# The gated two-layer kernel: one broadcast transfer in place of two, later waits for the softmax sums, and three small subtractions on another engine

## The chip, the cores and the metric

The kernel runs on one core of one Trainium2 chip. The core has a matrix engine (TensorE, "PE" in the profile, with weight loads "PEld"), a vector engine (VectorE, "DVE"), an activation engine (ScalarE, "ACT"), GpSimd ("POOL") and SyncE ("SP"), which here issues every DMA. The engines run side by side, each works through its own instructions in order, and they wait for each other on semaphores. The metric is device time in microseconds (us). Three runs of the kernel took 3362.52, 3364.63 and 3368.56 us, a median of 3364.63.

## The reference

Four residual steps on `x` (32 images x 100 rows x 256): cross-attention and a mixture of experts (layer 0), cross-attention and a quantised feed-forward (layer 1). The change lies in the attention of layer 1:

```python
q_hk = (hidden_q @ Wq.T).reshape(Bv, Sv, H, K)
q_big = jnp.einsum('bshk,hkq->bshq', q_hk, w_kc_q)
q_big = _apply_rope(q_big, sin_q[None, :, None, :], cos_q[None, :, None, :])
kv_r = _apply_rope(kv_c, sin_k[None], cos_k[None])
q_r = jnp.einsum('bshq,hqr->bhsr', q_big, W_qr)
k_r = jnp.einsum('bld,hdr->bhlr', kv_r, W_kr)
scores = jnp.einsum('bhsr,bhlr->bhsl', q_r, k_r)
attn = jax.nn.softmax(scores, axis=-1)
ctx_c = jnp.einsum('bhsl,bld->bhsd', attn, kv_r)
ctx_lat = jnp.einsum('bhsd,hkd->bhsk', ctx_c, w_kc_kv)
return ctx_lat.transpose(0, 2, 1, 3).reshape(Bv, Sv, H * K) @ Wo.T
```

There are 16 heads, 100 query rows and 1444 keys of 64 channels for each image. The softmax subtracts each row's maximum and divides by the row's sum of exponentials.

## The kernel before

The phases follow one another: loads, layer 0's attention, its experts, a weight phase, layer 1's attention (`phase_l1_attention`, L838) and the feed-forward (L1695). Only the attention of layer 1 is changed.

**Groups, images, chunks.** It takes the 32 images in eight groups of four (`G = 4`, `NG = 8`). A group begins with a head (16 steps, one for each attention head), which makes the queries of the four images and the row maxima of the first one's first chunk. Then come the images j = 0 to 3; each has two chunks c = 0 and 1 of 800 query columns (eight heads), and each chunk has 12 key tiles in six pairs q = 0 to 5. I call a chunk by image and chunk: (0,1) is the second chunk of the first image of a group. A pair has two slots; slots 0 to 11 of an image are chunk 0, slots 12 to 23 chunk 1.

**A pair.** PE makes scores for two key tiles (L1628 to L1632), ACT takes the exponentials (L1471), PE multiplies them with the values (L1644), POOL adds the two exponential tiles (`add_pair`, L1187), and DVE adds that to the chunk's running sum `acc` (`add_sums`, L1291 and L1294), one pair later.

**Row maxima of the next chunks.** Beside this, in most slots, PE makes two or three further score tiles in three banks `c_m_ps` (`maxima_unit`, L1539), and DVE reduces each (`reduce_unit`, L1267). PE may refill a bank only when DVE has reduced it, so a DVE that stands still soon stops PE. At certain units DVE also makes `mneg` (L1271), and SP carries these to the row `mrow` (`load_combined`, L1020): steps 0 to 3 are for the next image, 4 to 6 for the current one.

**Denominators.** When a chunk is over, PE sums `acc` over partitions (`sums`), ACT copies the result to `oden`, and SP brings it to 100 partitions (`fold_denominators`, L999). DVE takes the reciprocals (`invert`, L1273), SP writes them to DRAM (`write_inverses`, L1003) and reads them back, each row repeated over 64 partitions (`spread_inverses`, L1007), and DVE multiplies (`normalise`, L1277, tile `ct`). In the group loop `invert` stands at the end of pair q = 2 of the following chunk and `normalise` at the end of q = 5. SP is one queue: a transfer that waits holds up all behind it.

**Keys.** The next image's keys are kept as a rounded part `k1` and a remainder `k2`. POOL makes the remainders in three pieces (`low_keys`, L1163), one in each of the pairs q = 3, 4 and 5 of chunk 1; in a group's head DVE does the same job (`split_keys`, L1252). ACT copies each piece to the other partitions (L1432).

Of the kernel before, what the change touches and what calls it, by code (L numbers as in the profile page):

```python
# [14 lines left out]
LK, DL = 1444, 64  # L15
# [822 lines left out]
def phase_l1_attention(nc, outer, sem, io, m):  # L838
# [16 lines left out]
    with ExitStack() as ctx:  # L855
# [121 lines left out]
        with nc.Block() as block:  # L977
            @block.sync
            def _(sp):
# [27 lines left out]
                def spread_inverses(ch):  # L1007
                    sp.wait_ge(rdb_row, 16 * (ch + 1))
                    sp.wait_ge(ct_ready, PRIMED + ch)
                    for i in range(2):  # L1010
                        sp.dma_start(rdb[i * DL:(i + 1) * DL, :], io["den"][i * HALFQ:(i + 1) * HALFQ].partition_broadcast(DL)).then_inc(rdb_loaded, 16)
# [45 lines left out]
                def group(it, more):  # L1057
                    for j in range(G):
# [3 lines left out]
                        if j > 0:  # L1062
                            fold_denominators(b * CH - 1)
                        if j > 0:
                            write_inverses(b * CH - 1)
                        load_combined(it, j, 6)
                        if j > 0:
                            spread_inverses(b * CH - 1)
# [14 lines left out]
                        write_inverses(b * CH)  # L1083
                        if j + 1 < G:
                            load_combined(it, j + 1, 2)
                        spread_inverses(b * CH)
                        if j + 1 < G:
                            load_combined(it, j + 1, 3)
# [38 lines left out]
            def _(g):  # L1127
# [35 lines left out]
                def low_keys(b, j, k):  # L1163
                    cols = slice(k * 4 * KP, (k + 1) * 4 * KP)
                    g.wait_ge(k1_hi, PRIMED + b * 6 + k + 1)
                    g.sem_inc(m.carrier, 1)
                    g.tensor_tensor(k2[j % 2][0:DL, cols], kd[:, cols], k1[j % 2][0:DL, cols].bitcast(F32), ALU.subtract).then_inc(k1_ready, 1)

# [20 lines left out]
                def group(it, more):  # L1189
                    for u, j, c, q in pairs():  # L1190
# [11 lines left out]
                        if j + 1 < G and c == 1 and q >= 3:  # L1202
                            low_keys(b + 1, j + 1, q - 3)
# [24 lines left out]
            def _(v):  # L1228
# [48 lines left out]
                def normalise(ch, c):  # L1277
                    v.wait_ge(rdb_loaded, 32 * (ch + 1))
                    v.tensor_tensor(ct[:, c, :], onum[:], rdb[:], ALU.mult).then_inc(ct_ready, 1)
# [55 lines left out]
                def group(it, more):  # L1335
                    for u, j, c, q in pairs():
# [17 lines left out]
                        if (j, c) != (0, 0) and q == 2:  # L1354
                            invert(ch - 1)
                        if (j, c) != (0, 0) and q == 5:
                            normalise(ch - 1, 1 - c)
                        if more and (j, c, q) == (G - 1, 0, 4):
# [766 lines left out]
```

## Time and profile before

| | |
|---|---|
| median of three runs | 3364.63 us |
| the profiled execution | 3362.52 us |
| its span, first to last instruction | 3360.6 us |
| PE busy | 2867.2 us (85%) |
| DVE busy | 2437.6 us (73%) |
| POOL busy | 1773.9 us (53%) |
| ACT busy | 1485.8 us (44%) |
| mean granted TensorE clock | 0.935 of 2.4 GHz |

An engine's busy time sums its instructions. "Idle before" tells how long an engine stood still just ahead of an instruction, and the releaser is what ended that. All eight groups show the same pattern at the same places.

### The profile page before, as it was taken

To read this page: it belongs to the slowest core of one execution; us is meant where nothing else is said; L and a number is where in the kernel's file an instruction comes from. 1 tells how busy PE (TensorE), PEld (TensorE's weight loads), DVE (VectorE), ACT (ScalarE), POOL (GpSimd) and SP (SyncE) were. 2 spreads that over 40 slices of the span, in tenths; PEclk is the share of its full clock that TensorE was granted. 3 is DMA by queue.
4 is the path that set the end of the run, shared out by engine and by line. 5 is a ranking of instruction groups with operands and counts; after the bars stand their busy time and mean duration, and the time that the engine had idled before them with its cause. 6 is when DMAs were issued, how large, how long until landed. Compare 5 with 4: busy or idle time off the path is not lost. (4 is left out here: it accounts for less than half of the span.)

```text
span 3360.6 us, 61691 instructions
## 1 busy us (share of the span) xinstructions
PE 2867.2 (85%) x18352; PEld 1927.7 (57%) x18352; DVE 2437.6 (73%) x4098; ACT 1485.8 (44%) x3074; POOL 1773.9 (53%) x1268
## 2 busy tenths in 40 slices
PE   5999979999788998998998898899899899887345
PEld 4777769999554554564565555455456456554123
DVE  6877755444487787787777778778778777776887
ACT  2333322222155545545545545554554554544456
POOL 0000022222266766757676676776675667664566
PEclk9988879999799999999999999999999999998566
DMA  4000010000300100100000000000000000010100
GB/s 110 0 0 0 0 47 10 10 7 8 79 11 16 25 12 18 23 11 21 18 16 17 20 21 14 19 22 12 19 22 12 20 18 16 11 47 21 57 13 24
DMA packets 130244, 71.05 MB, mean 21 GB/s; under 512 B 83582, under 2 KB 124510, under 8 KB 129880
## 3 DMA queue, kind: packets, MB, share of 16 engines
q1 hardware_dynamic: 129944, 67.45, 8.1%
q8 instruction: 139, 2.28, 0.3%
q14 instruction: 161, 1.32, 0.1%
HBM read 56.95 MB, written 10.04 MB: 20 GB/s over the span
## 5 line engine op out<-in xcount | busy, mean ns | idle before, releaser
L1187 POOL TENSOR_TENSOR c_psum<-c_p 120x800 f32<-120x800 f32 (+1 forms) x384 | 752.5, 1963 | 487.4 <-ACT c_p L1471 277.7
L1471 ACT ACTIVATE c_p<-c_s_ps 120x400 f32<-120x400 f32 (+1 forms) x1536 | 657.2, 507 | 499.8 <-PE c_s_ps L1632 463.1
L1267 DVE TENSOR_REDUCE c_mpart<-c_m_ps 128x1 f32<-128x484 f32 x1080 | 655.8, 652 | 158.5 <-PE c_m_ps L1539 157.0
L1644 PE MATMUL c_o_ps<-c_p,c_val 120*64 120x400 f32 (+1 forms) x3072 | 609.7, 519 | 22.6 <-ACT c_onum L1438 11.4
L1539 PE MATMUL c_m_ps<-c_kmax,c_q 64*128 64x484 f32 x1080 | 324.8, 459 | 116.7 <-DVE c_mpart L1267 112.9
L1294 DVE TENSOR_TENSOR c_acc<-c_acc,c_psum 120x800 f32<-120x800 f32 x256 | 348.7, 1362 | 65.2 <-POOL c_psum L1187 63.1
L1178 POOL TENSOR_TENSOR l_rr<-c_psum,l_rr 96x400 f32<-96x400 f32 x256 | 260.8, 1040 | 192.3 <-DVE l_rr L1316 192.2
L1644 PEld LDWEIGHTS c_o_ps<-c_p,c_val 120*64 120x64 f32 (+1 forms) x3072 | 189.2, 137 | 276.0 <-issue 163.7
L1539 PEld LDWEIGHTS c_m_ps<-c_kmax,c_q 64*128 64x128 f32 x1080 | 144.6, 189 | 341.1 <-DVE c_mpart L1267 273.8
L1575 PE MATMUL c_s_ps<-c_xt,l_a 128*96 128x400 f32 x1536 | 311.2, 352 | 10.6 <-DVE l_rr L1316 8.1
L1628 PE MATMUL c_s_ps<-c_q,c_k 64*120 64x400 f32 (+1 forms) x1536 | 311.6, 369 | 2.6 <-ACT c_p L1471 2.6
L1630 PE MATMUL c_s_ps<-c_q,c_k 64*120 64x400 f32 (+1 forms) x1536 | 295.1, 349 | 0.0
L1632 PE MATMUL c_s_ps<-c_q,c_k 64*120 64x400 f32 (+1 forms) x1536 | 295.0, 348 | 0.0
L1575 PEld LDWEIGHTS c_s_ps<-c_xt,l_a 128*96 128x96 f32 x1536 | 240.4, 162 | 90.3 <-issue 36.2
L528 POOL TENSOR_TENSOR b_act_lo<-b_act,b_act_hi 128x400 fp32r<-128x400 f32 x88 | 91.9, 1049 | 293.6 <-ACT b_act_hi L672 293.6
L1413 ACT ACTIVATE c_q<-c_o_ps 64x400 fp32r<-64x400 f32 x256 | 127.8, 499 | 248.6 <-PE c_o_ps L1565 243.8
L717 PE MATMUL b_gu_ps<-b_xt,l_a 128*128 128x400 f32 x1056 | 213.1, 354 | 7.8 <-DVE b_gated L563 7.7
L717 PEld LDWEIGHTS b_gu_ps<-b_xt,l_a 128*128 128x128 f32 x1056 | 195.6, 194 | 11.9 <-DVE b_gated L563 11.8
L1628 PEld LDWEIGHTS c_s_ps<-c_q,c_k 64*120 64x120 f32 (+1 forms) x1536 | 160.9, 184 | 61.6 <-issue 31.5
L1630 PEld LDWEIGHTS c_s_ps<-c_q,c_k 64*120 64x120 f32 (+1 forms) x1536 | 166.0, 184 | 5.7
L1632 PEld LDWEIGHTS c_s_ps<-c_q,c_k 64*120 64x120 f32 (+1 forms) x1536 | 165.8, 184 | 1.2
L1316 DVE TENSOR_TENSOR c_psum<-c_s_ps,c_qcos 96x800 f32<-96x800 f32 x128 | 125.7, 982 | 19.1 <-PE c_s_ps L1575 17.1
(252 smaller groups left out, 5021.9 us busy)
## 6 DMA issues: line engine op xcount, KB each, us to landing
c_rdb<-l_denominators SPq DMA_DIRECT2D x128, 100.0 KB, 2.7
c_kv<-in_ctx SPq DMA_DIRECT2D x32, 360.0 KB
c_mrow<-c_mneg SPq DMA_DIRECT2D x288, 0.5 KB, 2.0
x_rows<-in_x SPq DMA_DIRECT2D x4, 800.0 KB
x_spill<-x_rows SPq DMA_DIRECT2D x8, 400.0 KB
l_xa<-x_spill SPq DMA_DIRECT2D x8, 400.0 KB
c_xr<-x_spill SPq DMA_DIRECT2D x32, 100.0 KB
x_spill<-c_xr SPq DMA_DIRECT2D x32, 100.0 KB
```

The costliest lines, as they stand in the source:

```text
L717: mm = pe.matmul(gu_ps[:, t % 2, j, 0:T], w[wi][:, k, t * 128:(t + 1) * 128], xt[x][:, k, :], start=(i == 0 and k == 0), stop=(i == 2 and ...
L1178: g.tensor_tensor(rot[:, i % 4, a, :], psum[0:HALF, i % 2, a * T:(a + 1) * T], rs[:, i % 2, (1 - a) * T:(2 - a) * T], ALU.add).then_inc(ro ...
L1187: g.tensor_tensor(psum[0:k, u % 2, :], p[0:k, 2 * u % 4, :], p[0:k, (2 * u + 1) % 4, :], ALU.add).then_inc(psum_ready, 1)
L1267: v.tensor_reduce(mpart[:, t, bank:bank + 1], m_ps[:, bank, 0:4 * KP], AX.X, ALU.max, negate=True).then_inc(mpart_ready, 1)
L1294: v.tensor_tensor(acc[0:k, :], acc[0:k, :], psum[0:k, q % 2, :], ALU.add).then_inc(acc_ready, 1)
L1471: a.activation(p[0:k, w % 4, i * HALFQ:(i + 1) * HALFQ], s_ps[0:k, (2 * w + i) % 4, 0:HALFQ], ACT.Exp).then_inc(exp_ready, 1)
L1539: pe.matmul(m_ps[:, bank, 0:4 * KP], q1[rows, j, q], kmax[rows, bank // 2 if half == 0 else bank - 1, :], start=True, stop=True).then_inc( ...
L1575: mm = pe.matmul(wide_banks(i)[0:HALF, a, 0:T], m.a[w][:, k, HEADS[i], a * HALF:(a + 1) * HALF], xt[x][:, k, :], start=(q == 0 and k == 0) ...
L1628: pe.matmul(bank[i][0:k], k1[j % 2][side[i], keys], q1[side[i], j, q[i]], start=False, stop=False, skip_group_check=True)
L1630: pe.matmul(bank[i][0:k], k2[j % 2][side[i], keys], q1[side[i], j, q[i]], start=False, stop=False, skip_group_check=True)
L1632: pe.matmul(bank[i][0:k], k1[j % 2][side[i], keys], q2[side[i], j, c, :], start=False, stop=True, skip_group_check=True).then_inc(s_ready, 1)
L1644: mm = pe.matmul(o_ps[i * DL:(i + 1) * DL, 0:HALFQ], val[0:k, j % 2, r, :], p[0:k, w % 4, i * HALFQ:(i + 1) * HALFQ], start=(r == 0), stop ...
```

## The change

One DMA over 128 partitions takes the place of the two over 64 each, and `normalise` waits for 16 instead of 32 increments a chunk. On SP, `write_inverses` now stands behind `load_combined` 6 (chunk 0) or 2 and 3 (chunk 1). `invert` moves from q = 2 to q = 3. The three subtractions of `low_keys` move from POOL to DVE, behind `invert` and `normalise` of the same pairs.

```diff
@@ spread_inverses (SP)
-                    for i in range(2):
-                        sp.dma_start(rdb[i * DL:(i + 1) * DL, :], io["den"][i * HALFQ:(i + 1) * HALFQ].partition_broadcast(DL)).then_inc(rdb_loaded, 16)
+                    sp.dma_start(rdb[:], io["den"].rearrange("(i n) -> i n", i=2).unsqueeze(1).broadcast_to((2, DL, HALFQ))).then_inc(rdb_loaded, 16)
@@ group (SP)
                         if j > 0:
                             fold_denominators(b * CH - 1)
+                        load_combined(it, j, 6)
                         if j > 0:
                             write_inverses(b * CH - 1)
-                        load_combined(it, j, 6)
-                        if j > 0:
                             spread_inverses(b * CH - 1)
...
                         fold_denominators(b * CH)
-                        write_inverses(b * CH)
                         if j + 1 < G:
                             load_combined(it, j + 1, 2)
+                            load_combined(it, j + 1, 3)
+                        write_inverses(b * CH)
                         spread_inverses(b * CH)
-                        if j + 1 < G:
-                            load_combined(it, j + 1, 3)
@@ low_keys (POOL)
-                def low_keys(b, j, k):
-                    cols = slice(k * 4 * KP, (k + 1) * 4 * KP)
-                    g.wait_ge(k1_hi, PRIMED + b * 6 + k + 1)
-                    g.sem_inc(m.carrier, 1)
-                    g.tensor_tensor(k2[j % 2][0:DL, cols], kd[:, cols], k1[j % 2][0:DL, cols].bitcast(F32), ALU.subtract).then_inc(k1_ready, 1)
...
-                        if j + 1 < G and c == 1 and q >= 3:
-                            low_keys(b + 1, j + 1, q - 3)
@@ normalise, group (DVE)
-                    v.wait_ge(rdb_loaded, 32 * (ch + 1))
+                    v.wait_ge(rdb_loaded, 16 * (ch + 1))
...
-                        if (j, c) != (0, 0) and q == 2:
+                        if (j, c) != (0, 0) and q == 3:
                             invert(ch - 1)
                         if (j, c) != (0, 0) and q == 5:
                             normalise(ch - 1, 1 - c)
+                        if j + 1 < G and c == 1 and q >= 3:
+                            split_keys(it * G + j + 1, j + 1, [q - 3])
```

SP's instructions in chunk (0,1), in a row; `c_mrow<-c_mneg` are the transfers of `load_combined`, `c_rdb<-l_denominators` is `spread_inverses`. Before:

```order
79 L1001 DMA c_den<-c_oden 100x1x8
80 L1005 DMA l_denominators<-c_rden 100x8
81 L1021 REGISTER_ALU
82 L1017 DMA c_mrow<-c_mneg 1x128x1 x2
83 L1008 ISA
84 L1011 DMA c_rdb<-l_denominators 64x400 x2
85 L1021 REGISTER_ALU
86 L1017 DMA c_mrow<-c_mneg 1x32x1
87 L1017 DMA c_mrow<-c_mneg 1x96x1
```

and now:

```order
79 L1001 DMA c_den<-c_oden 100x1x8
80 L1020 REGISTER_ALU
81 L1016 DMA c_mrow<-c_mneg 1x128x1 x2
82 L1020 REGISTER_ALU
83 L1016 DMA c_mrow<-c_mneg 1x32x1
84 L1016 DMA c_mrow<-c_mneg 1x96x1
85 L1005 DMA l_denominators<-c_rden 100x8
86 L1008 ISA
87 L1010 DMA c_rdb<-l_denominators 128x1x400
```

The write of the inverses went from ahead of the four `mrow` transfers to behind them, and the two spreads of 64 partitions became one.

DVE's instructions in the same chunk, pairs q = 2 and 3; `c_rden<-c_den` is `invert`, `c_mpart<-c_m_ps` the reductions. Before:

```order
532 L1275 RECIPROCAL c_rden<-c_den 100x8
533 L1266 REGISTER_ALU
534 L1267 TENSOR_REDUCE c_mpart<-c_m_ps 128x1
535 L1266 REGISTER_ALU
536 L1267 TENSOR_REDUCE c_mpart<-c_m_ps 128x1
537 L1288 REGISTER_ALU
538 L1293 ISA
539 L1294 TENSOR_TENSOR c_acc<-c_acc,c_psum 120x800
540 L1266 REGISTER_ALU
541 L1267 TENSOR_REDUCE c_mpart<-c_m_ps 128x1
542 L1266 REGISTER_ALU
543 L1267 TENSOR_REDUCE c_mpart<-c_m_ps 128x1
```

and now:

```order
532 L1256 TENSOR_REDUCE c_mpart<-c_m_ps 128x1
533 L1255 REGISTER_ALU
534 L1256 TENSOR_REDUCE c_mpart<-c_m_ps 128x1
535 L1277 REGISTER_ALU
536 L1282 ISA
537 L1283 TENSOR_TENSOR c_acc<-c_acc,c_psum 120x800
538 L1255 REGISTER_ALU
539 L1256 TENSOR_REDUCE c_mpart<-c_m_ps 128x1
540 L1255 REGISTER_ALU
541 L1256 TENSOR_REDUCE c_mpart<-c_m_ps 128x1
542 L1263 REGISTER_ALU
543 L1264 RECIPROCAL c_rden<-c_den 100x8
```

`invert` moved behind four reductions and one running sum; in the new kernel the first `split_keys` follows it at once.

## Rows read from the trace of the kernel before

**Rows 1.** The page's first part: busy time of each engine.

```profile
PE 2867.2 (85%) x18352; PEld 1927.7 (57%) x18352; DVE 2437.6 (73%) x4098; ACT 1485.8 (44%) x3074; POOL 1773.9 (53%) x1268
```

**Rows 2.** Waits: engine, tile, line <- releaser: us in total, times, longest.

```profile
PE c_m_ps L1539 <- DVE c_mpart L1267: 112.9, 99, 3.4
...
DVE c_rden L1275 <- DMA c_den<-c_oden: 52.1, 24, 3.8
...
ACT c_k L1432 <- POOL c_k L1167: 23.2, 30, 1.4
```

**Rows 3.** Timeline, DVE, one group: start us, us, instruction [idle before <-releaser].

```profile
1550.47 0.20 DVE L1275 RECIPROCAL c_rden<-c_den 100x8 f32<-100x8 f32 x1 [3.79 <-DMA c_den<-c_oden]
...
1578.49 0.20 DVE L1275 RECIPROCAL c_rden<-c_den 100x8 f32<-100x8 f32 x1 [1.00 <-DMA c_den<-c_oden]
...
1609.07 0.20 DVE L1275 RECIPROCAL c_rden<-c_den 100x8 f32<-100x8 f32 x1 [1.62 <-DMA c_den<-c_oden]
```

**Rows 4.** Timeline, PE, the same group.

```profile
1551.86 0.77 PE L1539 MATMUL c_m_ps<-c_kmax,c_q 64*128 64x484 f32 x1 [3.41 <-DVE c_mpart L1267]
...
1612.42 1.05 PE L1539 MATMUL c_m_ps<-c_kmax,c_q 64*128 64x484 f32 x3 [0.97 <-DVE c_mpart L1267]
```

**Rows 5.** Windows: stretch, PE, PEld, DVE, ACT, POOL busy, clock, DMA share, GB/s.

```profile
1552.00:1557.00 5.00, 5.00 (x21) 3.09 (x23) 4.05 (x7) 3.01 (x6) 0.88 (x1) 0.50 0.00 0
```

**Rows 6.** Sources L1257 and L1167: durations in ns, min/median/max, of the subtraction.

```profile
L1257 DVE TENSOR_TENSOR c_k<-c_kd,c_k x24: 644/646/1180, 950.0 to 2861.9; 64x484 fp32r<-64x484 f32 x24
...
L1167 POOL TENSOR_TENSOR c_k<-c_kd,c_k x72: 1194/1944/1983, 1003.9 to 3038.5; 64x484 fp32r<-64x484 f32 x72
```

**Rows 7.** The page's sixth part: the spread, KB of one, us to landing.

```profile
c_rdb<-l_denominators SPq DMA_DIRECT2D x128, 100.0 KB, 2.7
```

**Rows 8.** Windows in the fold, the write and the spread (columns as rows 5).

```profile
1704.84:1704.96 0.12, 0.12 (x2) 0.08 (x1) 0.12 (x1) 0.00 (x0) 0.12 (x1) 1.00 0.24 17
1713.08:1713.14 0.06, 0.06 (x2) 0.06 (x3) 0.04 (x1) 0.00 (x0) 0.06 (x1) 1.00 0.59 32
1738.40:1739.00 0.60, 0.60 (x6) 0.05 (x2) 0.60 (x1) 0.00 (x0) 0.60 (x2) 1.00 0.32 115
...
1738.40:1740.40 2.00, 2.00 (x13) 1.25 (x10) 2.00 (x3) 1.07 (x3) 2.00 (x3) 1.00 0.40 102
```

**Rows 9.** Timeline, SP: issues of mrow, write and spread.

```profile
1556.26 1.16 SPq L1017 DMA_DIRECT2D c_mrow<-c_mneg  x2
...
1712.29 0.29 SPq L1005 DMA_DIRECT2D l_denominators<-c_rden  x1
1713.57 1.12 SPq L1011 DMA_DIRECT2D c_rdb<-l_denominators  x2
...
1735.96 0.28 SPq L1005 DMA_DIRECT2D l_denominators<-c_rden  x1
```

**Rows 10.** Timeline, DVE: last step ahead of the chain's write, then `normalise`.

```profile
1560.59 0.16 DVE L1271 TENSOR_REDUCE c_mneg<-c_mpart 128x1 fp32r<-128x3 f32 x1
...
1565.07 0.56 DVE L1279 TENSOR_TENSOR c_ct<-c_onum,c_rdb 128x400 f32<-128x400 f32 x1
...
1614.90 0.16 DVE L1271 TENSOR_REDUCE c_mneg<-c_mpart 128x1 fp32r<-128x3 f32 x1
...
1622.01 0.58 DVE L1279 TENSOR_TENSOR c_ct<-c_onum,c_rdb 128x400 f32<-128x400 f32 x1
...
1641.30 0.65 DVE L1250 CAST c_kmax<-c_m_ps 64x484 fp32r<-64x484 f32 x1 [1.58 <-ACT c_kmax L1421]
...
1648.31 0.92 DVE L1279 TENSOR_TENSOR c_ct<-c_onum,c_rdb 128x400 f32<-128x400 f32 x1
...
1667.02 0.16 DVE L1271 TENSOR_REDUCE c_mneg<-c_mpart 128x1 fp32r<-128x3 f32 x1
...
1675.94 0.56 DVE L1279 TENSOR_TENSOR c_ct<-c_onum,c_rdb 128x400 f32<-128x400 f32 x1
...
1742.72 1.07 DVE L1279 TENSOR_TENSOR c_ct<-c_onum,c_rdb 128x400 f32<-128x400 f32 x1
```

## The prediction, made before the changed kernel ran

> **What bounds the kernel now.** I read four views: the engines' busy shares, the list of waits, the timelines of DVE, PE and SP through one group of layer 1's attention, and short windows inside single transfers. PE is the fullest engine at 85% [rows 1], so a saving or a loss counts as far as it changes PE's idle time or clock. DVE is PE's main partner: PE stood still 112.9 us, in 99 places, because DVE had not yet reduced a bank of maxima [rows 2]. DVE itself waited 52.1 us, 24 times, for the folded denominators ahead of `invert`: three times a group, 3.79, 1.00 and 1.62 us [rows 2, 3]. The trace ties the two together: after DVE's 3.79 us PE stands 3.41 us, after the 1.62 us PE stands 0.97 us [rows 4]. Behind the longest stop the granted clock reads 0.50 (1.2 GHz) for 5 us, with PE busy throughout [rows 5]. A stop of DVE in a chunk with maxima thus reaches PE less some 0.4 us, and one of 3.4 us costs clock as well.
>
> All sums below are for one group, times eight. They are made against the profiled execution, 3362.52 us (span 3360.6), which is 2.1 us under the median of 3364.63.
>
> **`invert` one pair later.** Four reductions and a running sum now stand between the old place of the reciprocal and the new one, about as much work as the longest wait of 3.79 us (some 2.4 us of reductions and 1 us or more of sum, and the fold's transfer runs beside them). The three waits go: 6.4 us of DVE a group. PE gets back 3.41 in (0,1), about 1.0 in (1,0), 0.97 in (1,1). What is late next is the other end of the chain, `normalise`.
>
> **Subtractions from POOL to DVE.** There are 72, nine a group. On POOL one takes 1.94 us in the middle, on DVE 0.65, up to 1.18 [rows 6]. POOL is only 53% busy [rows 1], so its relief alone is worth nothing; ACT's 23.2 us of waiting for the pieces [rows 2], 2.9 a group, goes, and I count 1.0 of it (bounds 0 and 2.9) because PE can run ahead. DVE gains 9 x 0.65 = 5.9 us a group (up to 10.6). In (0,1) DVE waits anyway at `normalise`, as worked out below, and this covers them; in (1,1) one piece costs PE 0.65, and in (2,1) I charge 0.6 in all. Without that cover each piece would cost its 0.65.
>
> **The order on SP.** The write must now wait for the last `mrow` step of the chunk. In (0,1), (1,1) and (2,1) that step follows DVE's `mneg` by two transfers, 1.16 us [rows 9], the write by 0.1, and the write needs 1.28 us until the spread may be issued (1713.57 - 1712.29 [rows 9]). What queues behind the spread on SP is the store of the rows, the key load and the next `mrow` steps; their users are half an image away, and I charge nothing.
>
> **One spread for two.** This is the step on which the sign hangs. The operands of the two old transfers each begin with a dimension of 64; the source of the new one is 2 x 64 x 400, outermost 2. The trace shows how the outermost dimension shares a transfer out. The fold, whose source has four rows (`oden[0:128:32]`), holds a flat share of 0.24 of 16 engines, so four; the write with 100 rows reaches 0.59, so about ten; the spread, with others beside it, averages 0.40 over its length and moves 102 GB/s [rows 8]. Four of 16 and ten of 16 are the largest numbers up to 16 that divide 4 and 100. For 2 and 128 that is two engines. The Trainium skill, "DMA: Bandwidth & Descriptors", sections "Why a DMA increments its semaphore by 16 and not by 1" and "Rules for kernel authors", says the same: a transfer started from SP uses the largest count up to 16 that divides the slowest dimension of both sides, and a leading broadcast dimension confines it. By its figure of about 27 GiB/s an engine, 64 rows of 1600 bytes would take an estimated 3.5 us.
>
> The price here: in the window 1738.40 to 1739.00 the transfer moves 115 GB/s at a share of 0.32, so 115 / (0.32 x 16) = 22 GB/s an engine, 72 ns for 1600 bytes. Over its whole length it is 102 / (0.40 x 16) = 16 GB/s, 100 ns. Two engines with 64 packets each need 4.6 us (6.4 by the slower price), in place of four packets an engine, 0.3 us, inside the 2.7 us to landing [rows 7]. So landing takes 2.4 + 4.6 = 7.0 us; the lower end is today's 2.7 plus the second issue's 0.57, 3.3 us, the upper 8.8. I take 7.0, from the window with least beside it.
>
> **Where `normalise` then stands.** From the end of `mneg` (or of the reciprocal) the data is there after 0.1 + 1.2 + 0.1 + 1.3 + 7.0 = 9.7 us, or 8.4 us where no `mrow` step is in the way. DVE comes there by itself as follows [rows 10]:
> - (0,1): 1565.07 - 1560.75 = 4.3, with one subtraction 5.0. Wait 4.7, PE 4.3; minus 3.41 returned: +0.9. The clock falls here before and after.
> - (1,0): nearly even (I set 0), with the 1.0 returned: -1.0.
> - (1,1): 1622.01 - 1615.06 = 6.95, with one subtraction 7.6. Wait 2.1, PE 1.7; minus 0.97, plus 0.65: +1.4.
> - (2,0): `invert` now follows the rounding of the keys, which ends at 1641.95; data at 1650.5, DVE at 1648.31. Wait 2.2, PE about 1.9: +1.9.
> - (2,1): 1675.94 - 1667.18 = 8.8, with two subtractions 10.1: no wait, +0.6 for the subtractions.
> - head: write at 1735.96 [rows 9], data 8.3 us later at 1744.2, DVE at 1742.72: wait 1.5, PE +1.1.
> - (3,0) and (3,1): no row above; I set +0.5 together (bounds 0 and 2).
>
> The sum is 0.9 - 1.0 + 1.4 + 1.9 + 0.6 + 1.1 + 0.5 = 5.4, less 1.0 for ACT, 4.4 a group and 35 us in all. The last chunk's chain stands bare at the end of the phase: + 7.0 - 3.3 = 3.7. That gives 3362.5 + 39 = 3401, or 3403 on the median's footing; I say 3402.
>
> With the skill's estimate of 3.5 us in place of 4.6 each wait would be 1.1 us shorter, the group near zero, and the time some 3366.
>
> **The rivals.**
> - *The spread still uses all engines.* For it: the destination has 128 partitions, and total bytes are the same. Against it: the shares of 0.24 and 0.59. Then landing is 3.3 us, the chain takes 6.0 us, `normalise` in (0,1) waits 1.0, others never. PE gets 3.41 - 0.6 + 1.0 + 0.97 - 0.65 - 0.6 + 1.0 = 5.1 a group, 41 in all: 3324 on the median's footing. It decides from the point at which landing is under about 5.7 us.
> - *Two engines, but PE has slack for the waits.* For it: DVE is idle 27% of the time, and PE runs ahead of DVE by a pair in places. Against it: 3.79 gave 3.41. If each new wait reaches PE with 1.5 us less rather than 0.4, five terms shrink by 1.1: -0.1 less 1.0 a group, so -9 plus 3.7: about 3359.
> - *Two engines, slower packets.* At 100 ns landing is 8.8; 1.8 us more in seven places, 12.6 a group, 101 in all: 3503. Against it: the slow price comes from many engines reading at once. Waits of over 3.4 us in more places would also bring the half clock of [rows 5].
> - *The order on SP hurts by itself*, whatever the transfer: in (0,1) the write goes out some 11 us later than before (1562.0 against 1550.7). Its price is in the first rival's 0.6 only.
>
> **Chances.** Forecast 0.58 (own range 3380 to 3440), all engines 0.12, slack in PE 0.18, slower packets 0.12. A difference under 0.2%, 6.7 us, is what a measurement of this kernel can hardly tell from none. The slack case is split between faster (0.08) and same (0.10). Faster 0.20, same 0.10, slower 0.70. The range reaches from 3340 to 3465: it leaves out the first rival and the far part of the third.
>
> **What would show it.** The spread's row reads 200 KB with about 7 us to landing (3.3 if I am wrong), and the DMA share within it about 0.12. `invert` waits for nothing. `normalise` (new line L1268) shows idle time ended by the spread: about 4.7 us in (0,1), 2 in (1,1) and (2,0), 1.5 in the head, some 90 us over the run. PE's wait for the maxima stays at 110 us or grows. The subtraction's row on DVE has 96 instructions near 0.65 to 1.2 us, POOL's busy time falls by 72 times 1.2 to 1.9 us. The forecast is wrong if landing is short of 6 us, or if the waits of `normalise` come without idle time of PE.

## The result, and the profile after

| | before | after |
|---|---|---|
| median | 3364.18 us | 3499.6 us |
| the profiled execution | 3362.52 | 3511.37 |
| its span | 3360.6 | 3509.6 |
| mean granted clock | 0.935 | 0.911 |

The ratio is 1.0384, with a 95% interval of 1.0343 to 1.0424: the change costs some 129 us. I had forecast 3402 with a range up to 3465. The direction was right, the size far too small, and the time lies outside the range. The median in the table is that of four executions of after, one of which, at 4833.27 us with a clock of 0.723, was in a slow state and is left out of the ratio; the other three have a median of 3496.22 us.

The changed kernel, first part of the page (against [rows 1]) and the lines of the fifth and sixth part on the spread ([rows 7]):

```profile
PE 2942.7 (84%) x18344; PEld 1971.0 (56%) x18352; DVE 2449.7 (70%) x4170; ACT 1488.0 (42%) x3074; POOL 1640.1 (47%) x1196
...
L1268 DVE TENSOR_TENSOR c_ct<-c_onum,c_rdb 128x400 f32<-128x400 f32 x64 | 37.4, 585 | 153.4 <-DMA c_rdb<-l_denominators 153.3
...
c_rdb<-l_denominators SPq DMA_DIRECT2D x64, 200.0 KB
```

PE has no more work than before and is yet busy for 75 us longer; 153.3 us of `normalise`'s idle time are ended by the spread, where it was 1.8 before. The waits of the changed kernel (engine, tile, line <- releaser: us, times, longest), to be read against [rows 2]:

```profile
PE c_m_ps L1530 <- DVE c_mpart L1256: 170.3, 142, 5.5
DVE c_ct L1268 <- DMA c_rdb<-l_denominators: 153.3, 63, 5.7
ACT c_k L1423 <- DVE c_k L1246: 125.7, 48, 5.9
ACT c_onum L1429 <- DVE c_ct L1268: 103.4, 31, 4.5
```

The 52.1 us in which DVE waited for the fold have shrunk to 4.8. In their place stands one three times as large at `normalise`, and ACT waits behind it, twice: for the key pieces that DVE makes after `normalise`, and to be allowed to drain the next sums.

One such wait in full: the timelines of SP, DVE, PE and ACT of the changed kernel in chunk (0,1) of the third group.

```profile
1596.12 0.20 DVE L1264 RECIPROCAL c_rden<-c_den 100x8 f32<-100x8 f32 x1 [0.61 <-DMA c_den<-c_oden]
...
1598.42 4.94 SPq L1016 DMA_DIRECT2D c_mrow<-c_mneg  x4
1603.41 0.52 SPq L1005 DMA_DIRECT2D l_denominators<-c_rden  x1
1604.91 0.58 SPq L1010 DMA_DIRECT2D c_rdb<-l_denominators  x1
...
1612.13 0.58 DVE L1268 TENSOR_TENSOR c_ct<-c_onum,c_rdb 128x400 f32<-128x400 f32 x1 [5.27 <-DMA c_rdb<-l_denominators]
...
1613.90 0.85 PE L1530 MATMUL c_m_ps<-c_kmax,c_q 64*128 64x484 f32 x2 [5.02 <-DVE c_mpart L1256]
...
1613.68 0.60 ACT L1423 ACTIVATE c_k<-c_k 64x484 fp32r<-64x484 f32 x1 [5.45 <-DVE c_k L1246]
```

The reciprocal ran at 1596.12, but the write goes out only at 1603.41, behind four row transfers. The spread goes out at 1604.91 and DVE starts 7.2 us later; over the run it is 7.15 to 8.4 us wherever DVE waits (forecast 7.0). Three engines stand at once. Two windows inside the wait and behind it (columns as [rows 5]):

```profile
1609.50:1610.50 1.00, 0.00 (x0) 0.00 (x0) 0.00 (x0) 0.00 (x0) 0.00 (x0) 1.00 0.13 48
...
1612.00:1617.00 5.00, 3.10 (x16) 2.72 (x16) 4.57 (x8) 2.30 (x5) 1.17 (x1) 0.50 0.04 5
```

In the first no compute engine does anything; a DMA share of 0.13 is two engines of 16, at 24 GB/s each. In the second PE works at the half clock.

**Where the 129 us are.** Seven whole groups of layer 1's attention hold the same 11118 matmuls in every kernel. The windows of before, of after, and of three kernels that come below (two spreads restored; VectorE held; only `invert` moved), each in its own fence:

```profile
973.80:2884.30 1910.50, 1726.98 (x11118) 1034.57 (x11116) 1476.43 (x2115) 956.61 (x2085) 1306.45 (x910) 0.98 0.08 18
```

```profile
985.00:3017.30 2032.30, 1786.33 (x11118) 1064.20 (x11116) 1487.21 (x2179) 959.30 (x2085) 1187.21 (x847) 0.95 0.09 17
```

```profile
972.00:2881.40 1909.40, 1730.23 (x11118) 1030.31 (x11116) 1508.74 (x2178) 955.98 (x2085) 1205.39 (x847) 0.98 0.08 18
```

```profile
978.00:2959.20 1981.20, 1757.18 (x11118) 1041.08 (x11116) 1582.01 (x2276) 956.61 (x2085) 1189.23 (x847) 0.97 0.07 17
```

```profile
972.00:2849.40 1877.40, 1715.71 (x11118) 1027.71 (x11116) 1488.36 (x2116) 956.11 (x2085) 1300.96 (x910) 0.98 0.08 18
```

The first number behind the stretch is its length, the second PE's busy time; the difference is PE's idle time. Before to after the stretch grows by 121.8 us, of which PE's idle time (183.5 to 246.0) makes 62.5. The other 59.3 are the same matmuls taking longer, with the clock at 0.95 in place of 0.98. So about half of the loss is PE working at a slower clock. As a cross-check, an estimate: a mean of 0.98 stands for some 76 us at the half clock in this stretch, 0.95 for some 203; half of the 127 us between them is 64, less what fell on idle PE. With two decimals, each of the two may be off by some 20 us.

### The profile page after: what moved, and what is told of

Read it like the earlier page. It is cut to its first block and busy times, and to the rows that moved or that the text cites. A ratio compares the mean times of both kernels' runs of the same rounds, so it can differ in the third digit from the quotient of the medians.

```text
span 3509.6 us, 61563 instructions
## 1 busy us (share of the span) xinstructions
PE 2942.7 (84%) x18344; PEld 1971.0 (56%) x18352; DVE 2449.7 (70%) x4170; ACT 1488.0 (42%) x3074; POOL 1640.1 (47%) x1196
## 5 line engine op out<-in xcount | busy, mean ns | idle before, releaser
L1635 PE MATMUL c_o_ps<-c_p,c_val 120*64 120x400 f32 (+1 forms) x3072 | 629.2, 533 | 27.5 <-ACT c_onum L1429 16.3
L1530 PE MATMUL c_m_ps<-c_kmax,c_q 64*128 64x484 f32 x1080 | 340.8, 471 | 174.1 <-DVE c_mpart L1256 170.3
L1530 PEld LDWEIGHTS c_m_ps<-c_kmax,c_q 64*128 64x128 f32 x1080 | 153.2, 194 | 405.8 <-DVE c_mpart L1256 329.4
L1283 DVE TENSOR_TENSOR c_acc<-c_acc,c_psum 120x800 f32<-120x800 f32 x256 | 322.4, 1259 | 63.8 <-POOL c_psum L1178 61.8
L1619 PE MATMUL c_s_ps<-c_q,c_k 64*120 64x400 f32 (+1 forms) x1536 | 319.8, 375 | 2.3 <-ACT c_p L1462 2.3
L1623 PE MATMUL c_s_ps<-c_q,c_k 64*120 64x400 f32 (+1 forms) x1536 | 302.9, 355 | 0.0
L1621 PE MATMUL c_s_ps<-c_q,c_k 64*120 64x400 f32 (+1 forms) x1536 | 302.6, 355 | 0.0
L1619 PEld LDWEIGHTS c_s_ps<-c_q,c_k 64*120 64x120 f32 (+1 forms) x1536 | 165.0, 188 | 60.6 <-issue 32.1
L1621 PEld LDWEIGHTS c_s_ps<-c_q,c_k 64*120 64x120 f32 (+1 forms) x1536 | 172.3, 188 | 4.8
L1623 PEld LDWEIGHTS c_s_ps<-c_q,c_k 64*120 64x120 f32 (+1 forms) x1536 | 172.7, 188 | 0.9
L1268 DVE TENSOR_TENSOR c_ct<-c_onum,c_rdb 128x400 f32<-128x400 f32 x64 | 37.4, 585 | 153.4 <-DMA c_rdb<-l_denominators 153.3
```

What stands on the lines that cost most here:

```text
L1283: v.tensor_tensor(acc[0:k, :], acc[0:k, :], psum[0:k, q % 2, :], ALU.add).then_inc(acc_ready, 1)
L1530: pe.matmul(m_ps[:, bank, 0:4 * KP], q1[rows, j, q], kmax[rows, bank // 2 if half == 0 else bank - 1, :], start=True, stop=True).then_inc( ...
L1619: pe.matmul(bank[i][0:k], k1[j % 2][side[i], keys], q1[side[i], j, q[i]], start=False, stop=False, skip_group_check=True)
L1621: pe.matmul(bank[i][0:k], k2[j % 2][side[i], keys], q1[side[i], j, q[i]], start=False, stop=False, skip_group_check=True)
L1623: pe.matmul(bank[i][0:k], k1[j % 2][side[i], keys], q2[side[i], j, c, :], start=False, stop=True, skip_group_check=True).then_inc(s_ready, 1)
L1635: mm = pe.matmul(o_ps[i * DL:(i + 1) * DL, 0:HALFQ], val[0:k, j % 2, r, :], p[0:k, w % 4, i * HALFQ:(i + 1) * HALFQ], start=(r == 0), stop ...
```

## The experiments

The change has four parts: the reciprocal a pair later, SP's order, the key subtractions on DVE, and the single spread. All ratios are to the kernel before on the same chip in the same job (medians 3361.47, 3366.85 and 3363.77 us in the three jobs), with 95% intervals. They are not the quotients of the medians shown, and differ from them by up to 0.2%.

| kernel | median, us | ratio |
|---|---|---|
| after, two spreads | 3366.34 | 1.0021 [1.0004, 1.0038] |
| before, single spread only | 3435.59 | 1.0221 [1.0193, 1.0249] |
| before, keys on DVE only | 3403.57 | 1.0119 [1.0088, 1.0150] |
| before, late `invert` and SP's order | 3350.61 | 0.9963 [0.9945, 0.9982] |
| after, flat single spread | 3363.33 | 0.9998 [0.9983, 1.0014] |
| single spread only, row ahead of it | 3455.86 | 1.0267 [1.0234, 1.0300] |
| before, late `invert` only | 3325.97 | 0.9894 [0.9859, 0.9928] |
| after, two spreads, DVE held | 3447.87 | 1.0254 [1.0221, 1.0287] |
| after, key piece ahead of `normalise` | 3485.41 | 1.0365 [1.0328, 1.0402] |
| after, SP's order of before | 3488.73 | 1.0391 [1.0357, 1.0426] |
| after, two spreads of 4 x 16 rows | 3380.45 | 1.0059 [1.0038, 1.0080] |

**1. Is it the spread?** The changed kernel with the two spreads of before:

```diff
-                    sp.dma_start(rdb[:], io["den"].rearrange("(i n) -> i n", i=2).unsqueeze(1).broadcast_to((2, DL, HALFQ))).then_inc(rdb_loaded, 16)
+                    for i in range(2):
+                        sp.dma_start(rdb[i * DL:(i + 1) * DL, :], io["den"][i * HALFQ:(i + 1) * HALFQ].partition_broadcast(DL)).then_inc(rdb_loaded, 16)
...
-                    v.wait_ge(rdb_loaded, 16 * (ch + 1))
+                    v.wait_ge(rdb_loaded, 32 * (ch + 1))
```

> The changed kernel with the two spreads of 64 partitions put back (and the wait for 32 increments); the later reciprocal, the order on SP and the subtractions on DVE stay. Theory A (the single spread runs on two DMA engines, lands after 7.6 us instead of 2.7, and that alone makes the loss): landing 2.7 us, DVE's wait for the spread falls from 153 us to under 20 us, PE's wait for the maxima from 170 us to under 90 us, time 3315 to 3345 us, under the kernel before. Theory B (the order on SP, with the write of the inverses behind the mrow transfers, makes the loss): the spread still comes late, DVE waits over 60 us for it, time over 3400 us. Theory C (the subtractions on DVE hold up ACT): ACT still waits some 100 us for the pieces, time over 3380 us.

Measured 1.0021. The spread makes 1.0384 - 1.0021 = 3.6%, 122 us, nearly all of the loss. But the rest of the change, from which theory A expected a gain of some 20 to 50 us, gives none: 3366.34 lies in no theory's range. So there were two misses, and the next runs take them apart.

**2. The other parts alone.** Before with the single spread; before with the subtractions on DVE; before with `invert` at `q == 3` and SP's new order:

```diff
# before, single spread only
-                    for i in range(2):
-                        sp.dma_start(rdb[i * DL:(i + 1) * DL, :], io["den"][i * HALFQ:(i + 1) * HALFQ].partition_broadcast(DL)).then_inc(rdb_loaded, 16)
+                    sp.dma_start(rdb[:], io["den"].rearrange("(i n) -> i n", i=2).unsqueeze(1).broadcast_to((2, DL, HALFQ))).then_inc(rdb_loaded, 16)
# before, keys on DVE only
-                            low_keys(b + 1, j + 1, q - 3)
+                            split_keys(it * G + j + 1, j + 1, [q - 3])
# before, late invert and SP's order
-                        write_inverses(b * CH)
                         if j + 1 < G:
                             load_combined(it, j + 1, 2)
-                        spread_inverses(b * CH)
-                        if j + 1 < G:
                             load_combined(it, j + 1, 3)
+                        write_inverses(b * CH)
+                        spread_inverses(b * CH)
...
-                        if (j, c) != (0, 0) and q == 2:
+                        if (j, c) != (0, 0) and q == 3:
```

> The kernel before with the single spread over 128 partitions and nothing else changed. Theory A with slack: the transfer lands 4.3 us later than the pair (7.6 against 3.3), but in the old order the spread is issued 3 to 6 us earlier against the normalisation, so that most of it is hidden: DVE waits at most in (3,1) and in the head, some 1.5 and 2.1 us a group, time 3375 to 3400 us. If the slow spread costs its full 4.3 us at each of 64 places whatever the order, 3364 + 64 x 4 = 3600 us or more. If it costs nothing without the later reciprocal, 3364 us.

> The kernel before with the 72 subtractions moved from POOL to DVE and nothing else changed. Theory A: 5.9 us of DVE a group, covered for the most part, and ACT's waits of 23 us go: 3355 to 3380 us. Theory C (they hold up ACT and PE): ACT waits for the pieces longer than 23 us, time over 3390 us.

> The kernel before with the reciprocal one pair later and the changed order on SP, but two spreads and the subtractions on POOL. Theory A: DVE's 52 us of waiting ahead of the reciprocal go and PE gains 3.4 + 1 + 1 us a group and the clock behind the longest stop: 3310 to 3335 us. Theory B: the late write makes the normalisation wait; the spread is then late by over 2 us at many places and the time is over 3380 us.

Measured 1.0221, 1.0119 and 0.9963. The spread alone costs more than theory A said (3435.59 against 3375 to 3400). The keys cost instead of gaining, as theory C had it: ACT waits 64.2 us for the pieces, up from 23.2. The late `invert` with the new order brings 0.4%, between the ranges of both theories, where 30 to 50 us were expected. For the first, what PE's matmul on `c_mrow` and its weight load waited for (L1625 in the single-spread kernel: idle time before them, us and times, by releaser), and one stall:

```profile
  issue: 94.7, 50
  DMA c_mrow<-c_mneg: 56.0, 21
...
1573.70 0.30 SPq L1005 DMA_DIRECT2D l_denominators<-c_rden  x1
...
1579.94 0.60 SPq L1010 DMA_DIRECT2D c_rdb<-l_denominators  x1
1582.28 1.21 SPq L1016 DMA_DIRECT2D c_mrow<-c_mneg  x2
...
1587.80 0.69 PE L1625 MATMUL c_s_ps<-c_mrow,c_first 64*121 64x400 f32 x2 [3.91 <-DMA c_mrow<-c_mneg]
...
1587.28 0.57 DVE L1278 TENSOR_TENSOR c_ct<-c_onum,c_rdb 128x400 f32<-128x400 f32 x1 [0.43 <-DMA c_rdb<-l_denominators]
```

The same two in the kernel before (L1626):

```profile
  issue: 33.3, 38
...
  DMA c_mrow<-c_mneg: 2.5, 5
```

The 56.0 us are the matmul's own; of the 94.7 under "issue", 84.4 belong to the weight load, which runs beside the matmuls, so the two lines don't add up to PE's idle time. In the stall shown, DVE waits only 0.43 us. The victim is the row transfer that SP issues behind the spread: issued at 1582.28, it lets PE go on only at 1587.80, 5.5 us later (2.1 us at this place in the kernel before, 1560.84 to 1562.98), and PE stands 3.91 us. The change's own order, with the row ahead, removes that. Is that a gain?

**3. The row ahead of the slow spread.** The single-spread kernel with one line moved:

```diff
-                        spread_inverses(b * CH)
                         if j + 1 < G:
                             load_combined(it, j + 1, 3)
+                        spread_inverses(b * CH)
```

> The kernel before with the single spread alone, as in the run at 3435.6, but SyncE issues the row transfer of the next maxima (combined step 3) ahead of the spread in place of behind it. In the run at 3435.6 TensorE waited 56.0 us in 21 stalls for that row in c_mrow, and 61 us more of 'issue' stood at the same matmul than before. Theory Q, the row stands behind the slow spread in the queue's engines: both go, VectorE's 39.6 us of waiting for the spread grows by a little, and the time falls by 25 to 60, to 3375 to 3410. Theory V, VectorE's waits for the spread make the 74 us: it stays at 3425 to 3445.

Measured 1.0267, no faster than with the row behind (1.0221; the intervals just overlap). Its 3455.86 us lie above the ranges of both theories. From this kernel's waits, and its timelines in chunk (0,1):

```profile
PE c_m_ps L1538 <- DVE c_mpart L1266: 149.8, 101, 5.2
DVE c_ct L1278 <- DMA c_rdb<-l_denominators: 97.5, 40, 6.3
...
1577.95 0.30 SPq L1005 DMA_DIRECT2D l_denominators<-c_rden  x1
1582.65 5.09 SPq L1016 DMA_DIRECT2D c_mrow<-c_mneg  x4
1587.95 0.58 SPq L1010 DMA_DIRECT2D c_rdb<-l_denominators  x1
...
1595.46 0.57 DVE L1278 TENSOR_TENSOR c_ct<-c_onum,c_rdb 128x400 f32<-128x400 f32 x1 [4.34 <-DMA c_rdb<-l_denominators]
```

The wait for the row is gone, as theory Q said. But the row must itself wait for DVE's last maxima, so the spread goes out 10.0 us after the write (it was 6.2: 1579.94 - 1573.70), and DVE's waiting for the spread grows from 39.6 to 97.5 us. I had charged the place in SP's queue with nothing; this is the first sign that it has a price. The next run asks for it without a slow transfer.

**4. `invert` alone, SP's order left.**

```diff
-                        if (j, c) != (0, 0) and q == 2:
+                        if (j, c) != (0, 0) and q == 3:
                             invert(ch - 1)
```

> The kernel before with the reciprocal at q == 3 in place of 2 and nothing else: SyncE's order is that of before, two spreads, the keys' low parts on GpSimd. With SyncE's order moved as well the time was 3350.6 (0.9963). Theory I, the reciprocal's place makes all of that: 3345 to 3356. Theory O, the order on SyncE costs something back, since write and spread then stand behind a row transfer that waits for VectorE: 3325 to 3342. A third, the order gives the gain and the reciprocal's place nothing: 3357 to 3372.

Measured 0.9894, 36 us faster than before, and the fastest kernel of the study. Theory O holds. With the new order it was 0.9963, so the order costs 0.7%, 23 us. The reciprocal and SP's timeline at the same place, first this kernel, then the one with the new order:

```profile
1540.29 0.20 DVE L1275 RECIPROCAL c_rden<-c_den 100x8 f32<-100x8 f32 x1 [0.60 <-DMA c_den<-c_oden]
...
1540.52 0.31 SPq L1005 DMA_DIRECT2D l_denominators<-c_rden  x1
1541.91 1.16 SPq L1017 DMA_DIRECT2D c_mrow<-c_mneg  x2
1543.28 1.15 SPq L1011 DMA_DIRECT2D c_rdb<-l_denominators  x2
```

```profile
1543.79 0.20 DVE L1273 RECIPROCAL c_rden<-c_den 100x8 f32<-100x8 f32 x1 [0.60 <-DMA c_den<-c_oden]
...
1545.41 5.64 SPq L1017 DMA_DIRECT2D c_mrow<-c_mneg  x4
1551.09 0.51 SPq L1005 DMA_DIRECT2D l_denominators<-c_rden  x1
1552.60 1.13 SPq L1011 DMA_DIRECT2D c_rdb<-l_denominators  x2
```

In the first the spread follows the reciprocal's end by 2.8 us (1543.28 - 1540.49), in the second by 8.6 (1552.60 - 1543.99), since four row transfers stand ahead of the write and wait for maxima of DVE. DVE's wait for the spread is 1.8 us over the run in the first (one stall) and 16.3 in nine in the second, 14.5 us more; the rest of the 23 isn't traced to single waits.

**5. Why the single spread is slow.** The changed kernel, with a flat source (it leaves out the second half's denominators):

```diff
-                    sp.dma_start(rdb[:], io["den"].rearrange("(i n) -> i n", i=2).unsqueeze(1).broadcast_to((2, DL, HALFQ))).then_inc(rdb_loaded, 16)
+                    sp.dma_start(rdb[:], io["den"][0:HALFQ].partition_broadcast(128)).then_inc(rdb_loaded, 16)
```

> The changed kernel, but its single spread takes the first 400 denominators for all 128 partitions: destination, bytes (200 KB) and the place in SyncE's queue are those of the change, and only the outermost dimension of the source is 128 rows in place of 2 halves. Part of the values is left out by this (the second half's denominators). Theory A, the spread is slow because a source whose outermost dimension is 2 goes to 2 engines: it lands in about 2.4 + 8 x 0.072 = 3.0 us after the issue, VectorE's wait for it falls from 153.3 us to under 30, and the time is that of the changed kernel with two spreads (3366.3), 3355 to 3385. Theory B, one transfer of twice the bytes or partitions is slow by itself: the time stays at 3480 to 3500.

Measured 0.9998, and the page's row of the spread, with a window inside one in chunk (0,1):

```profile
c_rdb<-l_denominators SPq DMA_DIRECT2D x64, 200.0 KB, 3.0
...
1557.00:1557.50 0.50, 0.50 (x6) 0.49 (x4) 0.50 (x2) 0.00 (x0) 0.00 (x0) 0.50 0.46 144
```

Same bytes, same 128 partitions, same place in the queue: 3.0 us as calculated, and 130 us of the time gone. The share of 0.46 is at least seven engines, against two in the changed kernel. Theory A is confirmed, theory B excluded. An intermediate point, two spreads with sources of 4 x 16 rows:

```diff
-                        sp.dma_start(rdb[i * DL:(i + 1) * DL, :], io["den"][i * HALFQ:(i + 1) * HALFQ].partition_broadcast(DL)).then_inc(rdb_loaded, 16)
+                        sp.dma_start(rdb[i * DL:(i + 1) * DL, :], io["den"][i * HALFQ:(i + 1) * HALFQ].unsqueeze(0).unsqueeze(1).broadcast_to((4, DL // 4, HALFQ))).then_inc(rdb_loaded, 16)
```

> The changed kernel with two spreads (3366.3), each written with a source of 4 times 16 rows in place of 64, so that by theory A of the flat spread each goes to 4 engines in place of 16. If both queue on the same four, 32 packets of 72 ns stand behind 2.4 us on each: the later one lands in 4.7 us, VectorE waits 45 to 80 us for it in all, and the time is 3385 to 3430 (by 133 us for the 4.3 us of landing between 2.7 and 7.0, where the first part is still hidden). If they take different engines: landing 3.6, 3366 to 3385. If the number of engines were no matter: 3360 to 3372 and landing 2.7.

Measured 1.0059, and a time of 3380.45 us: below the range of the first case (3385 to 3430) and inside that of the second (3366 to 3385), so the time alone speaks for different engines. The trace decides. Waits, the issue and wait of one stall, and a window inside its transfers:

```profile
DVE c_ct L1269 <- DMA c_rdb<-l_denominators: 31.0, 24, 2.8
...
1574.41 1.19 SPq L1011 DMA_DIRECT2D c_rdb<-l_denominators  x2
...
1578.89 0.57 DVE L1269 TENSOR_TENSOR c_ct<-c_onum,c_rdb 128x400 f32<-128x400 f32 x1 [2.54 <-DMA c_rdb<-l_denominators]
...
1576.00:1578.40 2.40, 2.35 (x18) 0.97 (x14) 0.35 (x1) 1.69 (x4) 0.00 (x0) 1.00 0.24 81
```

From the first issue to DVE's start are 4.5 us, near the 4.7 of "both on the same four engines" and far from 3.6. With both transfers issued, the share over 2.4 us is 0.24, four engines of 16. Only the waits were overrated (31.0 against 45 to 80 us), and with them the time. The Trainium skill, "DMA: Bandwidth & Descriptors", section "Why a DMA increments its semaphore by 16 and not by 1", says that a transfer started from SP takes the lowest-numbered of the engines; the 4.5 us and the share of 0.24 agree.

**6. What a wait of DVE costs.** The changed kernel with two spreads, where VectorE is held ahead of `normalise` by work:

```diff
                         if (j, c) != (0, 0) and q == 5:
+                            for i in range(2):
+                                v.tensor_reduce(hold[0:KP, i:i + 1], kcos[:], AX.XY, ALU.max)
                             normalise(ch - 1, 1 - c)
```

> The changed kernel with two spreads (3366.3), where VectorE is held ahead of each of the 56 normalisations inside the groups by two extra reductions over a constant tile of 121 x 768, whose results nobody reads; about 0.95 us each, 1.9 together (by 1.49 us for 1280 columns), which is near what VectorE waited there in the changed kernel (17.1 us over 7 normalisations of a group). No transfer is changed. Theory H, a us in which VectorE is held at this place is a us of the kernel: 3366 + 56 x 1.9 = 3472, 3450 to 3490. Theory S, of my prediction, slack of TensorE takes up about two thirds: 3366 + 35 = 3401, 3390 to 3415. Theory D, VectorE's being held is cheap and the slow transfer itself hurts others on the queue: under 3390.

The added work, from the page of this kernel's groups:

```profile
L1349 DVE TENSOR_REDUCE c_hold<-c_kcos 121x1 f32<-121x768 f32 x112 | 100.8, 940 | 0.0
```

It adds 100.8 us of DVE work, and the ratio goes from 1.0021 to 1.0254, 2.3% or 78 us. DVE's waiting for the spread falls meanwhile from 16.3 to 1.9 us, so it is held for 86 us more: 0.9 us of kernel for each. From the flat spread to after it is the same, 130 us for the 142 of waiting between 11.4 and 153.3. The time is slightly under theory H's range and far over theory S's. With no slow transfer at all, the seven-group windows (two spreads, then DVE held) show the same two parts: PE idle grows from 179.2 to 224.0 us, and PE's busy time from 1730.2 to 1757.2 at the same matmuls. Here the clock's part is the smaller, 27.0 of 71.8 us. Theory D is excluded: most of the damage is done by DVE's standing there.

**7. Two repairs inside the changed kernel.** First the third key piece ahead of `normalise`:

```diff
+                        if j + 1 < G and c == 1 and q >= 3:
+                            split_keys(it * G + j + 1, j + 1, [q - 3])
                         if (j, c) != (0, 0) and q == 5:
                             normalise(ch - 1, 1 - c)
-                        if j + 1 < G and c == 1 and q >= 3:
-                            split_keys(it * G + j + 1, j + 1, [q - 3])
```

> The changed kernel (3499.6), but at q == 5 VectorE makes the third low part of the keys ahead of the normalisation that waits for the spread, in place of behind it; that is three times a group, 24 in all. Theory H, a us of VectorE's waiting is about a us of the kernel: its waiting (153.3 us) falls by 24 x 0.86 = 21, and the time by about as much, 3470 to 3485. Theory A, ScalarE's being held for that part adds to it (125.7 us of its waiting for parts fall to the 77.4 of the kernel with two spreads): 3440 to 3468. Theory N, the keys' place beside the wait does nothing: 3493 to 3505.

Measured 1.0365; the interval overlaps that of after, so a gain of the 6 us in the ratio is not shown. The median, 3485.41 us, is just above theory H's range. This kernel's waits:

```profile
DVE c_ct L1268 <- DMA c_rdb<-l_denominators: 150.3, 63, 5.7
ACT c_k L1423 <- DVE c_k L1246: 58.0, 37, 2.8
ACT c_onum L1429 <- DVE c_ct L1268: 152.8, 47, 4.9
```

ACT's waits for the pieces did fall, from 125.7 to 58.0, but its waits for `normalise` rose from 103.4 to 152.8: freed of one, it stands at the other. That speaks against ACT's part having a price of its own. DVE's waiting fell by 3.0 us where theory H wanted 21: the spread took longer in (0,1), 7.3 to 8.0 us from its issue in place of 7.2 to 7.6. Why is open.

Then SP's order of before in the changed kernel (write, step 2 or 6, spread, step 3), here its second place:

```diff
+                        write_inverses(b * CH)
                         if j + 1 < G:
                             load_combined(it, j + 1, 2)
+                        spread_inverses(b * CH)
+                        if j + 1 < G:
                             load_combined(it, j + 1, 3)
-                        write_inverses(b * CH)
-                        spread_inverses(b * CH)
```

> The changed kernel with SyncE's order of before: write, then the row transfer of step 2 (or 6), spread, then step 3. Without the single spread that order was worth 25 us (3350.6 with the new, 3326.0 with the old). Theory O, the same holds here: VectorE waits less than 153.3 us for the spread, the time is 3470 to 3485. Theory Q, with a slow spread the row behind it arrives late and TensorE waits for c_mrow, as it did by 56.0 us in the run with the single spread alone: the gain is used up, 3490 to 3520.

Measured 1.0391, the same as after within the intervals; the median, 3488.73 us, lies between the two theories' ranges, and the waits are those of theory Q. DVE's fall from 153.3 to 98.0 us, but PE now waits for the row (matmul and weight load, as in 2):

```profile
  issue: 85.3, 55
  DMA c_mrow<-c_mneg: 44.7, 18
```

In after the same two had 36.4 us on issue and nothing for the row. With a slow spread neither order is good: one side or the other stands.

## Why the prediction was wrong, step by step

Of the four parts, in us by the ratios times 3364 (the forecast adds up per group times eight):

| step | forecast | measured | from |
|---|---|---|---|
| `invert` later | -(3.41 + 1.0 + 0.97) x 8 = -43 | -36 | before to experiment 4 |
| SP's order | 0.6 x 8 = +5 | +23 | experiment 4 to its pair in 2 |
| keys on DVE | +2 | +20 | that to experiment 1 |
| single spread | +75 | +122 | experiment 1 to after |
| sum | +39 | +129 | |

Here the forecast's 75 is 39 less the other three. (The first rival's own sum was added wrongly: its terms make 4.5 a group, not 5.1, so its time should have read 3328.)

**What held.** Two engines; landing 7.0 (7.15 to 8.4 seen); the share in it, 0.12 (0.13); `invert` all but without its waits (4.8 us left); and (0,1) as the place of the longest wait of `normalise`. The Trainium skill, "DMA: Bandwidth & Descriptors", sections "Why a DMA increments its semaphore by 16 and not by 1" and "Rules for kernel authors", has the slowest dimensions decide the number of engines; the flat spread's 3.0 us agrees. The estimate by its figure, 3.5 us for 64 rows and a time of 3366, was too low: landing less 2.4 is 4.75 us or more, and the measurement decides. By place it went as follows (DVE's wait at `normalise`, mean of seven groups of the changed kernel; then the change of PE's idle time and of the chunk's length, mean of eight groups; all worked out from the timelines, us):

| chunk | wait forecast | wait | PE idle forecast | PE idle | length |
|---|---|---|---|---|---|
| (0,1) | 4.7 | 5.3 | +0.9 | +2.3 | +3.2 |
| (1,0) | 0 | 2.2 | -1.0 | -0.3 | +1.0 |
| (1,1) | 2.1 | 1.8 | +1.4 | +1.8 | +3.4 |
| (2,0) | 2.2 | 2.8 | +1.9 | +1.6 | +3.3 |
| (2,1) | 0 | 1.1 | +0.6 | +0.6 | +1.3 |
| (3,0) | not given | 0.4 | +0.5, with (3,1) | +1.4 | +2.7 |
| (3,1) and head | 1.5 in the head | 3.3 and 1.8 | +1.1 | +1.6 | +1.9 |
| sum | 10.5 | 18.7 | +5.4 | +9.0 | +16.8 |

The signs were right at every place, the sizes only at some.

**What failed first: "PE waits" was taken for "time".** Of the 12.4 us a group by which the length exceeds the forecast's 4.4 (5.4 less 1.0 for ACT), this is the larger part, 7.8 us. The sum had no price for the clock outside (0,1), where I wrote that it falls before and after. I named the danger only under a rival, for stops over 3.4 us. The last two columns differ by 7.8 us a group, and the windows give the same: 59.3 of 121.8 us are PE's busy time. Stops shorter than the 3.41 us of [rows 4] have it behind them too. PE's stop and the window around and behind it, in two places of the changed kernel's group:

```profile
1642.52 0.85 PE L1530 MATMUL c_m_ps<-c_kmax,c_q 64*128 64x484 f32 x2 [2.24 <-DVE c_mpart L1256]
...
1642.00:1647.00 5.00, 4.48 (x22) 3.33 (x24) 4.55 (x8) 2.29 (x5) 2.45 (x2) 0.66 0.03 0
...
1706.36 0.49 PE L1530 MATMUL c_m_ps<-c_kmax,c_q 64*128 64x484 f32 x1 [2.73 <-DVE c_mpart L1256]
...
1706.00:1711.00 5.00, 4.64 (x23) 2.74 (x23) 3.74 (x7) 2.05 (x5) 3.43 (x4) 0.66 0.01 3
```

PE is busy for 4.48 and 4.64 of 5 us and gets 0.66 of the clock. Read in steps of 2 us, this group has six dips under 0.9; the kernel before has two in its group of [rows 3], one of them [rows 5]. For the spread the count is: PE idle +66.8 us, PE busy +56.1 over the seven groups (1909.4 to 2032.3). My 75 for eight groups is about the idle part (66.8 x 8/7 = 76), but by luck: two errors cancel. DVE's waits were forecast at 10.5 us a group, "some 90 us over the run", and were 18.7 and 153.3: those of 2.2 us in (1,0), 1.1 in (2,1) and 3.3 in (3,1) were put at nothing or without a row. And each was to reach PE less 0.4 us. Of the 17 us a group that the single spread adds to DVE's waits (18.7 less 1.8 with two spreads) only 9.5 become idle time of PE. The clock part was left out.

**What failed second: SP's order.** "I charge nothing" for what stands behind the spread, and for what the write now stands behind only the issue time in three chunks; the first rival held 0.6 for it. It is 23 us, shown by experiment 4 against its pair in 2. The profile of before shows that the row steps wait for DVE's maxima; the chain write, spread, `normalise` became the late one as soon as the fold's wait was gone. A wait of SP on DVE was thus put into a chain on which DVE waits.

**What failed third: the keys.** I let (0,1) hide its three pieces behind the wait for the spread, and credited 1.0 a group for ACT. Moved alone they cost 40 us (1.0119); beside the late `invert` 20, and why the two differ is open. The pieces at `q == 3` and `q == 4` run ahead of the wait, where DVE isn't idle, and ACT's waiting did not fall but rose (23.2 to 77.4 us with two spreads). 72 pieces of 0.65 us or more are at least 47 us of DVE's time, and experiment 6 gives 0.78 us of kernel for a us of work ahead of `normalise`; at that price, an estimate, they cost 37 us.

Of the rivals, "slower packets" gave 3503, near the result for a reason that isn't true: packets were not slower. Its side remark, that long waits bring the half clock, was the part that came true. "Slack in PE" is refuted as a time by experiment 6, but not as a mechanism: of the some 76 us that DVE is held in seven groups there, only 44.8 become idle time of PE. The slower clock takes back most of what the slack saves.

**Open.** How much of the clock's part would remain if PE were given other work in its stops was not tried. The windows show that the clock is low behind a stop, and PE's busy time what it costs; they don't show what a shorter stop would have left.

## What to carry to other kernels

Before two transfers are merged into one, look at the outermost dimension of both sides: 200 KB landed in 3.0 us from a source of 128 rows and in over 7 from one of 2 x 64, and each us that VectorE waited for it came back as 0.9 us of kernel time, since TensorE depends on VectorE there. Where a producer of TensorE is held for a few us in many places, count its stops and then the clock: here PE's idle time was only half of the loss. In a queue that is in order, look for a transfer that waits for an engine and stands ahead of one for which that engine waits: here that cost 23 us with the two short spreads, while with the slow one neither order was better. Moving only the reciprocal and leaving the queue alone made the kernel 1.1% faster.

## What was not expected of the hardware

- A short transfer issued behind the slow one lands late with it: the row issued 2.3 us after the spread took 5.5 us in place of 2.1, and such rows let PE stand up to 4.2 us (56.0 us in 21 stalls), where before it was 0.5 at most.
- Two transfers of four engines each, issued one behind the other, use the same four: a DMA share of 0.24 over 2.4 us, and 4.5 us from the first issue, where separate engines would give an estimated 3.6.
- Behind stops of TensorE of 2.24 and 2.73 us the granted clock was 0.66 over five microseconds, with two of them at 0.50 (1.2 GHz, from 1643 to 1645 and from 1708 to 1710) while PE was busy again.
